# Windowed attention on one core: the low part of the exponential waits for VectorE's logits of the same step

### Which function is being tuned?

```python
attn = jnp.einsum('bhmc,bhnc->bhmn', q, k)
bias = bias_table[rel_idx.reshape(-1)].reshape(n, n, HEADS).transpose(2, 0, 1)
bias = fq(bias, axis=0)
attn = fq(attn) + bias[None]
attn = fq(attn)                    # fq: round(x / scale) to int8, times scale
attn = jax.nn.softmax(attn, axis=3)
out = jnp.einsum('bhmn,bhnc->bhmc', attn, v)
```

### Which lines change?

GpSimd, which at step n takes the low part of item n-4, also waits until VectorE has counted n+1 logits, so until `a2` of item n is written. VectorE issues that instruction in its step n+1, after ScalarE's `a1` of item n. Nothing else is changed; the last seven steps of the phase, which have no item n, have no such wait.

```diff
@@ -843,6 +843,8 @@
                     pool.wait_ge(hid, m + 1)
                     if stage(LAG_E + 4):
                         pool.wait_ge(pvd, m - 3)
+                    if stage(0):
+                        pool.wait_ge(a2d, n + 1)
                     src = e[r % 2][:].rearrange("p (a b n) -> p b a n", a=2, b=6)
                     for a in range(2):
                         last = nc.gpsimd.tensor_tensor(el[r][:, :, 2 * a, 0:N], src[:, :, a], eh[r][:, :, 2 * a, 0:N], ALU.subtract)
```

### What does the profiler show before the change?

The page is one execution under the profiler, slowest core; times in us unless marked ns, Lnnn a source line. Parts: engine busy times, 40 slices in busy tenths (PEclk is TensorE's granted clock), DMA queues, the critical chain, the costliest instruction groups (busy, mean ns, idle before and its releaser), DMA issues. The chain is left out here.

```text
span 5272.5 us, 116409 instructions
## 1 busy us (share of the span) xinstructions
PE 4052.1 (77%) x40394; PEld 2565.1 (49%) x40394; DVE 4000.4 (76%) x6728; ACT 3276.6 (62%) x5602; POOL 1510.9 (29%) x1844
## 2 busy tenths in 40 slices
PE   1686766774877777787845666999579999999999
PEld 1333544452666666666634443444244545455554
DVE  7797999999988888888954550000689999999985
ACT  0665777773878777787835663444456666666664
POOL 0201111111655555555632220000132222222210
PEclk9997778776999999999977788999789999999999
DMA  7773666664332232232237777887212222222222
GB/s 305 209 209 95 167 163 160 168 162 100 85 79 78 76 87 76 76 79 78 70 131 272 255 257 264 293 283 269 85 69 74 87 84 89 81 89 77 80 69 66
DMA packets 227873, 724.65 MB, mean 137 GB/s; under 512 B 30346, under 2 KB 128138, under 8 KB 206794
## 3 DMA queue, kind: packets, MB, share of 16 engines
q1 hardware_dynamic: 203402, 589.58, 38.3%
q0 software_dynamic: 24128, 130.26, 6.9%
HBM read 428.25 MB, written 291.50 MB: 137 GB/s over the span
## 5 line engine op out<-in xcount | busy, mean ns | idle before, releaser
L848 POOL TENSOR_TENSOR exp_lo<-exp,exp_hi 128x294 f16<-128x294 f32 x1024 | 779.7, 785 | 557.1 <-ACT exp_hi L919 554.5
L1610 PE MATMUL out_psum<-gelu_hi,w_parts 128*128 128x448 f16 x2016 | 605.7, 355 | 58.3 <-DVE w_parts L1786 31.1
L944 DVE SCALAR_TENSOR_TENSOR logit_int<-attn_int,scalars,bias_products 128x588 f16<-128x588 int8 x512 | 507.2, 991 | 120.2 <-ACT attn_int L925 91.0
L925 ACT ACTIVATE attn_int<-p_psum,scalars 128x588 int8<-128x588 f32 x512 | 384.7, 751 | 335.3 <-PE p_psum L455 309.6
L1646 ACT ACTIVATE gelu_pair<-h_psum,b_rows,w_unscale 128x448 f32<-128x448 f32 x448 | 324.5, 728 | 413.7 <-PE h_psum L1562 225.9
L1682 DVE BATCH_NORM_STATS2 ln_stats<-z_img 128x6 f32<-128x192 f32 x448 | 126.0, 344 | 558.0 <-DMA z_img<-zd 557.5
L890 PE MATMUL o_psum<-a_v,exp_hi 128*128 128x34 f16 x6144 | 383.3, 179 | 209.2 <-DVE a_o L968 196.4
L1346 PE MATMUL conv_psum<-c_in,toeplitz 128*128 128x448 f16 (+1 forms) x2304 | 466.4, 364 | 64.4 <-DMA dwb<-in_L_conv_dw_b_dram 64.3
L1562 PE MATMUL h_psum<-ln_parts_T,w_hi 128*128 128x448 f16 x2016 | 494.6, 354 | 18.9 <-DVE w_in L1745 16.9
L1610 PE MATMUL out_psum<-gelu_lo,w_parts 128*128 128x448 f16 x1344 | 476.0, 354 | 0.0
L890 PEld LDWEIGHTS o_psum<-a_v,exp_hi 128*128 128x128 f16 x6144 | 340.9, 96 | 276.5 <-issue 200.1
(11 more groups left out here) (313 smaller groups left out, 9725.0 us busy)
## 6 DMA issues: line engine op xcount, KB each, us to landing
k_diag<-kd SPq DMA_DIRECT2D x128, 384.0 KB, 5.1
toeplitz<-gd SPq DMA_DIRECT2D x48, 1024.0 KB, 16.8
yd<-y_out POOLq DMA_DIRECT2D x16, 2880.0 KB, 27.4
c_in<-yd SPq DMA_DIRECT2D x24, 1920.0 KB, 9.2
zd<-c_out POOLq DMA_DIRECT2D x24, 1792.0 KB, 13.8
z_img<-zd SPq DMA_DIRECT2D x16, 2688.0 KB, 9.4
x_chunk<-in_x_dram SPq DMA_DIRECT2D x12, 3136.0 KB, 10.1
x_img<-in_x_dram SPq DMA_DIRECT2D x16, 2352.0 KB, 15.9
```

The costliest lines, as they stand in the source:

```text
L848: last = nc.gpsimd.tensor_tensor(el[r][:, :, 2 * a, 0:N], src[:, :, a], eh[r][:, :, 2 * a, 0:N], ALU.subtract)
L925: nc.scalar.activation(a1[l % 2][:].rearrange("p (g n) -> p g n", g=G), pp[:, 0:G, 0:HG * N], ACT.Copy, scale=col(s, CP)).then_inc(a1d, 1)
L944: v.scalar_tensor_tensor(a2[r][:], a1[(l - LAG_A2) % 2][:], col(s, RAT), s.bpart[:], ALU.mult, ALU.add).then_inc(a2d, 1)
L1610: last = nc.tensor.matmul(po[:, t, 0:TCH], w, hx[:, f, cols], start=f == 0 and x == 0, stop=f == NF - 1 and x == len(steps) - 1)
```

### How fast was the old version?

| | before |
|---|---|
| time, median of 3 (lowest to highest) | 5272.45 us (5269.44 to 5273.74) |
| profiled execution: its time, its span | 5274.63 us, 5272.5 us |
| busy over the whole span: PE, DVE, ACT, POOL | 77%, 76%, 62%, 29% |
| from 1,400 to 2,600 us: VectorE's logits (L944) | 457 steps, 453.5 us busy |
| GpSimd's low parts (L848) in that stretch | 913 instructions, 695.4 us busy |
| ScalarE's exponentials (L918, L919) and first rounding (L925) | 340.5, 350.5 and 343.3 us busy |
| idle time of VectorE before L944, ended by ScalarE | 88.0 us, 42 times |
| idle time of ScalarE before L918, ended by GpSimd | 0.6 us, once |

### What was expected?

The prediction took attention to be bound by a loop of short waits between VectorE and TensorE. A gain of 128 times 0.18 us, 23 us, less some 3 us for restarts, made 5252 us, range 5220 to 5290.

### Did it help?

Change in run time: -0.3%.

| | before | after |
|---|---|---|
| time, median of 19 runs each (lowest to highest) | 5274.53 us (5268.04 to 5289.4) | 5259.14 us (5243.98 to 5284.04) |
| ratio, 95% interval | | 0.997 (0.996 to 0.998) |
| span of the profiled execution | 5272.5 us | 5249.1 us |
| attention, first to last start of the output a_o | 1325.4 us | 1303.6 us |

The kernel is 0.3% faster, 15.4 us between the medians.

A forecast was written before the change was run, and what follows sets the result against it.

The forecast's parts named there:

- What the logits lose by the collision: VectorE's attention logits take 0.99 us on average, 0.82 undisturbed by GpSimd; 0.17 us times 512 steps is 87 us busy time.
- Which logits still collide: With GpSimd's pair behind the logits, three steps of four run at 0.83 us; the fourth, after the reduction step, still collides.
- Where the gain comes: In every four attention steps, 0.18 us gained, half of one logits instruction's 0.38 us stretch; 128 times that is 23 us.
- the ring: Closed way of logits, GpSimd's pair, exponential, rounding, logits two steps on: about 4.4 us against 4.7 available, so mostly hidden.
- The restart at the turns of the loop: Restarting at the 16 turns of the attention loop gives back some 3 us of the gain.
- The way to the slower side: Ring closes later, delaying ScalarE and its rounding: 0.08 us a step, 41 us more, about 5310 us; slower by over 0.2%: 0.20.

### Why the prediction came out as it did

The prediction was 5252 us, range 5220 to 5290, and faster with a chance of 0.58. Measured were 5259.14 us and a ratio of 0.997: the direction and the range hold, and the gain is 15 us where 20 us were forecast, 23 us less 3 us for restarts. The place of the gain was wrong, and so was the price of what the wait adds.

The phase runs in units of 16 steps, two to a turn of the loop. A group is four steps, from one reduction over four outputs (L974) to the next; two of the eight groups of a turn open with the end of a unit, where VectorE has two more small instructions.

**The main cause.** GpSimd's subtraction and VectorE's logits get in each other's way, and the change moves GpSimd behind the logits. With GpSimd's subtraction cut to one column in 49 and no wait added, every logits instruction took 0.83 us and the attention phase 1289.5 us instead of 1325.4. Most of what the change wins of this lies at one spot: at the end of each unit, GpSimd's start came 0.03 us ahead of the logits, which took 1.33 us where VectorE works back to back and TensorE waits for it. The two groups of a turn that hold such a spot shortened by 0.51 and 0.55 us on the mean, about 16 us over 16 turns (14 us by the medians), out of 21.8 us in the phase.

**What the logits lose by the collision: right.** The prediction said that 0.17 us a step is lost in a collision with GpSimd. With the subtraction shortened, the mean fell from 0.992 to 0.826 us. The Trainium skill, page "SBUF — State Buffer", section "SBUF: two separate sides", calls the port pair that GpSimd and VectorE share "an exclusive lock, not a bandwidth split", taken by whichever starts first, where VectorE's instruction has two inputs in SBUF, as the logits have. Most of the trace before agrees on who wins: with GpSimd 0.03 us ahead the logits took 1.33 us, and with the logits 0.07 us ahead they took 0.81 us and GpSimd's pair 2.03 us instead of 1.41. But with both waiting for ScalarE's rounding the logits' record began 0.04 us ahead and they took 1.41 us, so at a few hundredths of a us the recorded starts do not tell who comes first. The traces agree less on the size: behind an instruction of about 0.71 us begun 0.03 us earlier, waiting it out and then taking the full 0.83 us would be an estimated 1.5 us, and 1.33 us were measured.

**Which logits still collide: right.** Three of four were to run undisturbed and the one after the longer step to collide. Measured in turn over the plain groups, those without a unit's end: 0.82, 1.14, 0.83 and 0.83 us.

**Where the gain comes: wrong.** The prediction took half of the 0.38 us by which the logits before the reduction were stretched, as a gain in each of 128 groups (0.18 us; half would be 0.19). Those logits did shrink, from 1.22 to 0.83 us, but three plain groups in a row, which hold nothing else, went from 27.90 to 27.98 us: nothing. Two things were mis-sized. VectorE had slack behind these logits: with the subtraction shortened a plain group falls from 9.23 to 9.14 us at the median, so of the 0.38 us only 0.09 us reached the time. And the ring took these back: with the change the plain groups take 9.29 us at the median, wherever they stand, and with the wait and four buffers 9.14 us again at all places but one. What the sum left out, the end of the units, brought the gain instead. That the total came near is chance. The sample behind the sum was one group of 9.39 us, which stands for one place in the turn; the mean of three in a row is 9.30 us, and most take 9.23 or 9.24 us.

**The ring: right in length, wrong in price.** Logits, subtraction, exponential, rounding, logits were added up to 4.4 us for two steps, and the shortest two steps after are 4.46 us, against 4.02 before. It was to hide mostly, as four steps take 9.39 us. With four exponential buffers, which open it, the groups outside the stalls are 0.15 us shorter at six places of seven, 15 us in 16 turns, and the kernel takes 5249.27 us, a ratio of 0.9943 where the change has 0.997; the same buffers without the wait give 0.9999 of the time before. The phases of the two profiled executions differ by less, 7.7 us. So the ring costs about 8 to 15 us, a quarter to a half of what the change would win without it. The average of four steps is what hid it from the sum: right after the step with the reduction, two logits lie only about 4.2 us apart (2013.68 to 2017.87 us in the trace before), and there the ring binds at once.

**The restart at the turns of the loop, 3 us:** not settled. The groups around the turn gained 7 us together, and their stalls vary by more than that.

**The way to the slower side,** a ring that delays each step by 0.08 us, came true in kind but not in size: 15 us over 512 steps is 0.03 us a step, and what the collision gives back is more. That the side of the wait matters shows in two other kernels: with the wait in one step of four, or with the wait for ScalarE's rounding, the kernel is 0.7% and 0.9% slower than before.

### What carries over to other kernels?

A collision of GpSimd and VectorE shows as longer instructions, not as idle time, and its mean tells little of its price: here 0.99 us on average went with 1325 us and, with other instructions stretched, with 1296 us. Sort the stretched ones by their place in the loop's period and look for the place where the engine runs back to back and another waits for its end; a few rare instructions there, such as those at a unit's end, can decide who begins first. A wait that moves one engine behind another closes a ring through every buffer that this engine frees, so give that buffer more depth together with the wait: here two more buffers took the ratio from 0.997 to 0.9943.

### What did the runs show of the hardware that was not expected?

- Who begins first decides over 0.5 us of a 0.83 us instruction, and the same order returned in nearly every turn: at the unit ends of the kernel before, GpSimd's record began 0.01 to 0.04 us ahead in 28 of 31 cases and the logits took 1.32 to 1.35 us. In the same trace the logits took 0.81 to 0.83 us in all 30 cases in which they began 0.05 to 0.08 us ahead of an idle GpSimd.
- At a few hundredths of a us the recorded starts do not settle it: with both engines made ready at the same moment the logits began 0.04 or 0.05 us ahead in 125 cases and took 1.40 or 1.41 us in every one, and GpSimd's pair, in the case shown, 1.94 us for 1.41. Both sides can lose in one collision.
- The logits are stretched by less than what is left of GpSimd's instruction when they begin: in the kernel before, with 0.7, 0.6, 0.4 and 0.2 us left they took 0.50, 0.39, 0.22 and 0.01 us longer on the mean, so some 0.2 us less each time.
- Size does not protect: VectorE's operation on 4 columns (o_run, two inputs in SBUF) took 0.16 us in all 32 cases of the kernel before, and 0.49 to 0.66 us in the 31 cases in which GpSimd was at work, with the wait in one step of four.
- Outputs that read one input from PSUM were not held: in the kernel before, 319 a_o (L968) lay wholly inside an instruction of GpSimd and took 0.35 us on the mean, as did the 16 that met none.
